# Row-wise scale-and-add over 16,384 rows: which rows each partition owns

**Profile.** One profiled execution on the slowest core, in us unless ns is written; L12 is line 12 of the kernel. 1 busy time (PEld: TensorE's weight loads), 2 busy tenths in 40 slices (PEclk: granted clock), 3 DMA queues, 4 the chain that ended last, 5 costly groups with the idle time before them and its releaser, 6 DMA issues.

```text
span 936.7 us, 964 instructions
## 1 busy us (share of the span) xinstructions
PE 14.0 (1%) x16; PEld 5.1 (1%) x16; DVE 792.9 (85%) x449; ACT 3.6 (0%) x5; POOL 287.1 (31%) x68
## 2 busy tenths in 40 slices
PE   5000000000000000000000000000000000000000
PEld 2000000000000000000000000000000000000000
DVE  2989899998897888978889798896988979889793
ACT  1000000000000000000000000000000000000000
POOL 1323333331233312333123332133321333213330
DMA  9999999999999999999999999999999999999998
GB/s 404 448 402 440 438 420 420 435 444 439 425 427 430 448 425 439 423 434 442 434 420 432 435 437 439 442 413 437 449 420 437 442 416 441 445 425 430 427 439 355
DMA packets 9539, 402.68 MB, mean 430 GB/s; under 512 B 1073, under 2 KB 1089, under 8 KB 1089
## 3 DMA queue, kind: packets, MB, share of 16 engines
q1 hardware_dynamic: 9504, 402.66, 99.6%
q10 hardware_dynamic: 34, 0.02, 0.0%
HBM read 268.45 MB, written 134.22 MB: 430 GB/s over the span
## 4 chain that ended last, share of the span: by engine, by line
DVE 46%; DMA 46%; issue 4%; PE 1%; DVEq 1%; SPq 0%; ACT 0%
DMA x_halves<-in_r_X_dram 46%; DVE products L173 18%; DVE init_tiles L191 15%; DVE x_halves L178 13%; PE alphas_all L145 1%; PE products L149 1%; DVE scales L173 1%; DVEq L41 0%; DMA init_tiles<-in_L_rec_alphas_dram 0%; DVEq L160 0%; SPq L94 0%; ACT bias_all L217 0%; DVEq L183 0%; SPq L104 0%; DVEq L185 0%
## 5 line engine op out<-in xcount | busy, mean ns | idle before, releaser
L204 POOL TENSOR_TENSOR x_halves<-x_halves,bias_all 128x2048 f32<-128x2048 f32 x64 | 286.9, 4503 | 621.6 <-DVE scales L173 621.6
L173 DVE CUSTOM_DVE_ANT_0 products<-x_halves,alphas_all 128x2048 f32<-128x2048 f32 x128 | 293.8, 2296 | 82.8 <-DMA x_halves<-in_r_X_dram 63.1
L191 DVE SCALAR_TENSOR_TENSOR init_tiles<-init_tiles,scales,x_halves 128x2048 f32<-128x2048 f32 x128 | 292.4, 2346 | 46.1 <-DMA init_tiles<-in_r_initial_dram 43.8
L178 DVE TENSOR_TENSOR x_halves<-x_halves,bias_all 128x2048 f32<-128x2048 f32 x64 | 203.9, 3225 | 0.0
L173 DVE DVE_READ_ACCUMULATOR2_ANT scales<- 128x1 f32 x128 | 17.9, 140 | 0.0
L145 PE MATMUL alphas_all<-init_tiles,ones 1*128 1x512 f32 x8 | 7.2, 1072 | 2.4 <-DMA init_tiles<-in_L_rec_alphas_dram 2.4
L149 PE MATMUL products<-init_tiles,ones 1*128 1x512 f32 x8 | 7.0, 1056 | 0.0
L149 PEld LDWEIGHTS products<-init_tiles,ones 1*128 1x128 f32 x8 | 2.7, 332 | 4.2 <-issue 3.6
L145 PEld LDWEIGHTS alphas_all<-init_tiles,ones 1*128 1x128 f32 x8 | 2.5, 325 | 5.5 <-issue 5.5
L217 ACT COPY bias_all<-products 128x512 f32<-128x512 f32 x4 | 2.3, 585 | 11.5 <-PE products L149 11.5
L217 ACT ACT_TABLE_LOAD x1 | 1.3, 1283 | 1.9 <-issue 1.9
## 6 DMA issues: line engine op xcount, KB each, us to landing
x_halves<-in_r_X_dram SPq DMA_DIRECT2D x32, 4096.0 KB, 29.5
out_dram<-init_tiles SPq DMA_DIRECT2D x1, 4096.0 KB, 29.4
out_dram<-init_tiles SPq DMA_DIRECT2D x2, 2048.0 KB, 13.5
init_tiles<-in_r_initial_dram SPq DMA_DIRECT2D x16, 29.0
out_dram<-init_tiles SPq DMA_DIRECT2D x15, 51.7
init_tiles<-in_L_rec_alphas_dram ACTq DMA_DIRECT2D x1, 8.0 KB
init_tiles<-in_L_rec_bias_dram ACTq DMA_DIRECT2D x1, 8.0 KB, 7.0
```

Source lines behind the costliest of these rows:

```text
L173: nc.vector.tensor_tensor_reduce(out=products[:], in0=x_halves[:, h, r], in1=alphas_all[:], scale=1.0, scalar=0.0, op0=ALU.mult, op1=ALU.a ...
L178: nc.vector.tensor_tensor(x_halves[:, h, r], x_halves[:, h, r], bias_all[:], ALU.add).then_inc(shifted[h][r], 1)
L191: nc.vector.scalar_tensor_tensor(out=row, in0=row, scalar=scales[:, h, r:r + 1], in1=x_halves[:, h, r], op0=ALU.mult, op1=ALU.add).then_in ...
L204: nc.gpsimd.tensor_tensor(x_halves[:, h, r], x_halves[:, h, r], bias_all[:], ALU.add).then_inc(shifted[h][r], 1)
```

**Starting point.**

| what | value |
|---|---|
| median of 3 runs | 938.08 us (937.91 to 938.29) |
| the profiled execution, its own time | 938.53 us |
| its span in the trace | 936.7 us |
| VectorE busy | 792.9 us, 85% |
| GpSimd busy | 287.1 us, 31% |
| main DMA queue | 402.66 MB, 99.6% of the 16 DMA engines' span |
| HBM read, written | 268.45 MB, 134.22 MB |

**Task.**

```python
B, D = (16384, 2048)          # float32; alphas is (D, 1), bias is (D,)
scale = X @ alphas
return initial * scale + X + bias
```

**Modification.** The view of a tile in DRAM is rebuilt. Before, tile n was 1,024 neighbouring rows, of which partition p had 8: its piece began at byte n * 8 MB + p * 64 KB. Now the whole array is split over the partitions first: partition p owns the 128 neighbouring rows from row 128 p, and its piece of tile n begins at byte p * 1 MB + n * 64 KB. The distance between the pieces of neighbouring partitions in DRAM is thus 1 MB where it was 64 KB. The same function gives the views of X, initial and out. The SBUF side, the piece lengths (32 KB of each partition for an X half, 64 KB for initial and out), the sizes of the transfers, the order of issue and every wait stay as they were.

```diff
     ROWS = HALVES * HALF_ROWS
-    TILE_ROWS = PARTITIONS * ROWS
-    TILES = B // TILE_ROWS
+    TILES = B // (PARTITIONS * ROWS)
...
-    assert B % TILE_ROWS == 0 and D % BANK == 0 and D % SPRAY == 0 and TILES % SLOTS == 0
+    assert B % (PARTITIONS * ROWS) == 0 and D % BANK == 0 and D % SPRAY == 0 and TILES % SLOTS == 0
...
         def tile_of(dram, n):
-            return dram[bass.ds(n * TILE_ROWS, TILE_ROWS), :].rearrange("(p r) d -> p r d", p=PARTITIONS)
+            return dram.rearrange("(p r) d -> p r d", p=PARTITIONS)[:, bass.ds(n * ROWS, ROWS), :]
```

**Predicted.** The transfer of 402.66 MB was taken to bound the kernel, with DMA engines in use 99.6% of the span at 430 GB/s. 938 us plus 21 us for colliding addresses gave 959 us, range 936 to 1050 us.

**Effect.** The edit cost 4.4% of the run time.

The changed kernel takes 979.4 us (977.2 to 981.58, 6 runs), the kernel before beside it 938.18 us (937.76 to 938.78, 6 runs): a ratio of 1.0442, 95% interval [1.0426, 1.0457]. The profiled execution took 979.54 us, its span is 977.7 us, 41.0 us more than before.

A forecast was written before the change was run, and what follows sets the result against it.

The forecast's parts named there:

- estimate from the Trainium skill's figures for 512 KiB and 2 MiB: All transfers at the 1 MB distance: between 3% and 23% would be lost, giving 967 to 1,220 us.
- The transfers bound the kernel, and every per cent of rate is a per cent of the span: Whole span: DMA engines in use 99.6% at 430 GB/s, so any rate loss lengthens the span equally; VectorE's waits only grow.
- queued behind the store and the load of initial: Chain that ended last: an X half takes about 32.9 us of each 58.05 us tile, behind those two transfers.
- No byte, no wait and no instruction goes, and the packets keep their number and size: Whole kernel: the change removes none of these; pieces stay at 32 to 64 KB and only DRAM addresses move.
- Engines that meet make packets longer: DRAM accesses 1 MB apart: if differing only in high address bits makes engines meet in the memory, packets take longer.
- the other side: A faster kernel: nothing can be won, as the engines already run full; faster by over 0.2% given 0.06.
- A loss of about 2%, 938 + 21 = 959 us: Likeliest case for the whole span: slower transfers from meeting addresses add 21 us to 938 us.
- the present kernel's own weaker slices: Size bounds from the kernel before: 420 GB/s held throughout gives 959 us, 402 GB/s gives 1002 us.
- No loss at all, 938 us: Rival: memory spreads 1 MB steps as well as 64 KB steps, engine rate stays the limit; chance a third.

**Why the kernel became slower, and why the prediction had the direction and half the size.**

**The main cause.** The change put the pieces that neighbouring partitions read or write exactly 1 MB apart, where they were 64 KB apart. With the distance 8 KB shorter than 1 MB and the same bytes moved in the same order (127 rows are left out, 127 done twice), the kernel took 938.29 us, ratio 1.0001 [0.9992, 1.0011] to the kernel before, against 1.0442 for the exact 1 MB. So the spread over 128 MB costs nothing, nor does it cost anything to read rows that lie far apart; the exact distance of 1 MB costs 41 us. That only powers of two do this is not shown. Halving the exact distance once and twice, with SyncE's loop written out, took the loss to 10.0 us and 1.4 us. Inside the memory this looks like addresses that meet in one part because only their high bits differ; the runs show the dependence on the distance, not the part in which they meet. The Trainium skill, "DMA: Bandwidth & Descriptors", section "Latency and other measured facts", lists losses at large power-of-two row pitches in copies between HBM tensors, and a cure by a few KiB of padding. The runs agree on the cure, with 8 KB less instead of 4 KiB more; they show 1.1% lost at 512 KB, where an estimate from the Trainium skill's 207 of 214 GB/s is 3%. The prediction's estimate from the Trainium skill's figures for 512 KiB and 2 MiB, 967 to 1,220 us (970 to 1,224 us without its rounding), held the measured 979.4 us. The Trainium skill calls collisions of streams in step an inference, and so they remain here.

**"The transfers bound the kernel, and every per cent of rate is a per cent of the span": right.** The DMA engines had packets under way for 99.6% of the span before and 99.5% after, the rate went from 430 to 412 GB/s, and 430 / 412 is the measured 1.044. VectorE's waits for the two loads grew from 106.9 to 147.6 us, all of the added 41 us, so nothing covered the slower transfers. One reading beside it was inexact: the load of an X half that ends the chain at 375.01 us in the kernel before was said to be queued behind the store and the load of initial. It was issued at 342.15 us and the store only at 342.68 us, so it stood behind the load of initial and not behind the store. Nothing in the sum hung on it.

**"No byte, no wait and no instruction goes, and the packets keep their number and size": right.** 9,504 packets and 402.66 MB on the main queue in both, 964 instructions in both.

**"Engines that meet make packets longer": right in kind.** The median packet kept its 1213 ns (32 KB) or 2418 ns (64 KB); the means rose to 1306 and 2489 ns through a slow minority. The added packet time, divided over the 16 engines, is 39.2 of the 41.0 us added to the span. What the packets of the kernel before took beyond their median is 3.0 us, counted in the same way, so there was little to win on the other side, as the prediction said.

**"A loss of about 2%, 938 + 21 = 959 us": this step failed in its size.** The term measured 41.2 us, 4.4%. I had priced the collision by the present kernel's own weaker slices, 420 and 402 GB/s. These show how the rate of an undisturbed kernel scatters over fortieths of its span, and say nothing of what a collision costs. The changed kernel has slices of 351, 354 and 359 GB/s, where the lowest of the kernel before is 402 but for its last, 355, which holds the end of the run. The range, 936 to 1050 us, held the time because it was left wide on the slow side, which as to the size is luck. No row of the kernel before held the price of a collision; its slices could bound nothing on that side.

**"No loss at all, 938 us", given a third: did not happen.** It is what a distance of 256 KB would nearly have given (939.15 us), or 1 MB less 8 KB.

**What the prediction had not asked: which array.** With only out at 1 MB the kernel took 996.46 us, 58.4 us more than before; with only X and initial at 1 MB, 951.88 us, 13.8 us more. The stores are the heavier part with half of the bytes. The trace of the changed kernel points elsewhere, to X: its packets have most of the added time (21.9 of 39.2 us), and VectorE waits for them. The stores show in it only when the 64 KB packets are told apart by their order: those of out average 2538 ns and those of initial 2443 ns, against 2419 ns before. In the run with only the store moved, X was read as before, and the 32 KB packets still averaged 1302 ns, against 1223 ns. In the run with only the loads moved, the rate was down before 200 us (379 GB/s in the first 60 us, 415 from 60 to 200 us, against 420 and 432) and back behind it (431 against 431). Why both together (41.2 us) cost less than the store alone stays open. So does why the loss is largest from 60 to 200 us (383 GB/s, against 423 to 426 from 400 to 800 us); with the tiles in reverse order of address it stayed there (373 GB/s), so it is not a matter of certain addresses. That stretch is also the one in which the stores begin.

**What to carry to other kernels.**

Where a kernel is bound by transfers, look at the distance in DRAM between what neighbouring partitions touch at once, for stores above all: exact distances of 512 KB and 1 MB cost 1.1% and 4.4% here against 64 KB, and 8 KB less than 1 MB brought all of it back. A full DMA share doesn't tell a fast packet from a slow one; compare the packets' mean duration, or GB/s, with the undisturbed kernel. The transfer that is waited for may be only the one that suffers: move one array at a time to find the one that causes it.

**What the runs showed of the hardware that was not expected.**

- At 1 MB the store alone cost 58.4 us for 134 MB, the loads alone 13.8 us for 268 MB, and both together 41.2 us.
- Stores with a distance of 1 MB lengthened loads whose own distance was 64 KB: the 32 KB packets of X from a mean of 1223 to 1302 ns.
- The loss is strongest from 60 to 200 us: 49 GB/s, then 18, 11 and 7, and 19 again from 800 to 900 us. With the kernel starting at the other end of the array it is strongest there too (59 GB/s). With only the loads at 1 MB it was gone from 200 to 600 us.
- The same distance with the tiles in reverse order and SyncE's loop written out took 989.86 us against 979.4 us. The times at 1 MB also scatter more: 991.99 to 1004.7 us for the store alone, against 937.6 to 938.92 us for the kernel before.
